# Root earlier in the layer norm, additions behind the attention's maximum, and strips issued by ScalarE

**Profile.** How to read it: one execution, slowest core, us unless ns; L and a number is a source line. 1 busy time by engine, 2 the same in 40 slices (tenths; PEclk the granted TensorE clock), 3 DMA queues, 4 the chain that set the end, 5 groups by cost and what they waited for, 6 DMA issues and landing times.

```text
span 3361.9 us, 72571 instructions; the slowest of 8 cores (3329.6 to 3361.9 us)
## 1 busy us (share of the span) xinstructions
PE 3223.3 (96%) x25728; PEld 1912.6 (57%) x25728; DVE 1778.0 (53%) x3459; ACT 818.2 (24%) x1650; POOL 592.3 (18%) x859
## 2 busy tenths in 40 slices
PE   4899999999999999999999999999979999999999
PEld 4876656565665656566565765656534444444444
DVE  4556655555555655555556555555555444444433
ACT  3543233323233333332332333323221000000000
POOL 2212122212222222212222211002222111100100
PEclk8999999999999999999999999999989999999999
DMA  9558889989998989999998988779987555535543
GB/s 241 168 110 136 149 151 147 148 127 145 151 145 138 151 150 147 139 148 145 146 144 137 152 141 126 110 114 169 213 168 173 180 169 167 166 117 169 166 116 107
DMA packets 867967, 502.95 MB, mean 150 GB/s; under 512 B 675488, under 2 KB 743072, under 8 KB 867616
## 3 DMA queue, kind: packets, MB, share of 16 engines
q1 hardware_dynamic: 792640, 333.12, 51.7%
q0 software_dynamic: 74976, 165.19, 26.1%
HBM read 305.16 MB, written 83.89 MB: 116 GB/s over the span
## 4 chain that ended last, share of the span: by engine, by line
PE 79%; DMA 10%; DVE 4%; issue 3%; SPq 2%; ACT 1%; POOL 1%; DVEq 0%; ACTq 0%; POOLq 0%
PE pj_ps L607 29%; PE pj_ps L612 23%; PE pj_ps L603 11%; DMA pt_big<-p_big 6%; PE o_ps L656 6%; PE s_ps L635 6%; DVE ngm L835 2%; DMA out<-xst 2%; SPq L346 1%; PE o_ps L572 1%; DMA W<-wqkv 1%; PE pj_ps L572 1%; DMA ast<-s_at 1%; ACT xT L726 1%; PE tr_ps L556 1%
## 5 line engine op out<-in xcount | busy, mean ns | idle before, releaser
L607 PE MATMUL pj_ps<-xT,W 128*128 128x512 bf16 x5760 | 1305.4, 380 | 0.0
L607 PEld LDWEIGHTS pj_ps<-xT,W 128*128 128x128 bf16 x5760 | 560.7, 98 | 642.0 <-issue 5.8
L835 DVE TENSOR_REDUCE ngm<-s_ps 128x1 f32<-128x128 f32 (+15 forms) x512 | 661.2, 1291 | 55.0 <-DVE s_ps L833 3.1
L859 DVE SCALAR_TENSOR_TENSOR at_st<-o_ps,rcp,bvt 128x128 f32<-128x128 f32 x512 | 179.0, 350 | 579.7 <-PE o_ps L656 568.8
L742 ACT ACTIVATE p_big<-s_ps,ngm 128x1024 bf16<-128x1024 f32 (+7 forms) x256 | 189.7, 741 | 1127.8 <-DVE ngm L835 1075.4
L612 PE MATMUL pj_ps<-xT 128*128 128x512 bf16 x2048 | 456.7, 384 | 0.0
L603 PEld LDWEIGHTS pj_ps<-W,xT 128*128 128x128 bf16 x7680 | 437.5, 98 | 19.6
L603 PE MATMUL pj_ps<-W,xT 128*128 128x128 bf16 x7680 | 448.4, 219 | 0.0
L612 PEld LDWEIGHTS pj_ps<-xT 128*128 128x128 bf16 x2048 | 202.2, 99 | 244.2 <-issue 11.7
L888 DVE TENSOR_SCALAR y<-pj_ps,mos_sb 128x512 f16<-128x512 f32 x128 | 96.0, 750 | 423.4 <-PE pj_ps L612 422.5
L635 PE MATMUL s_ps<-kT,qT 128*128 128x512 bf16 (+3 forms) x1200 | 301.0, 348 | 10.9 <-ACT p_big L742 10.5
(11 more groups left out here) (71 smaller groups left out, 2064.4 us busy)
## 6 DMA issues: line engine op xcount, KB each, us to landing
W<-wqkv POOLq DMA_DIRECT2D x256, 256.0 KB, 5.2
x_pc<-x SPq DMA_DIRECT2D x64, 512.0 KB, 8.5
s_at<-at_st SPq DMA_DIRECT2D x512, 64.0 KB, 4.0
xp<-x POOLq DMA_DIRECT2D x128, 256.0 KB, 4.0
xT<-wf POOLq DMA_DIRECT2D x128, 256.0 KB, 5.1
xst<-x SPq DMA_DIRECT2D x110, 256.0 KB, 3.4
ast<-s_at SPq DMA_DIRECT2D x110, 256.0 KB, 4.2
out<-xst SPq DMA_DIRECT2D x110, 256.0 KB, 2.5
```

The lines of the kernel that those rows point to most:

```text
L607: ins = pe.matmul(ps[:], W[:, w, k, :], xT[:, 4 * tc:4 * tc + 4, k, :], start=(k == 0), stop=(k == NK - 1))
L835: v.reduce_max(ngm[:, n % 4:n % 4 + 1], s_ps[:, base:base + nl], AXX, negate=True).then_inc(mx_done, 1)
L859: v.scalar_tensor_tensor(at_st[n % 3][:], o_ps[n % 2][:, 0:128], rcp[:, n % 4:n % 4 + 1], bvt[g % 2][:], ALU.mult, ALU.add).then_inc(o_don ...
```

**Timings so far.**

- runs: 3593.01, 3371.66, 3367.28 us; median 3371.66 us
- profiled execution: its time, and its span on the slowest core (7): 3363.46 us, 3361.9 us
- spans of the other cores: 3329.6 to 3347.3 us
- TensorE busy: 3223.3 us, 96%
- VectorE busy: 1778.0 us, 53%
- ScalarE busy: 818.2 us, 24%
- GpSimd busy: 592.3 us, 18%
- last chain of waits: TensorE 79%, DMA 10%, VectorE 4%

**Computes.**

```python
xn = _layernorm(x, axis=-1)                      # x: (8, 2048, 4096) f32
x = x + attn(xn) + ffn(xn)

# attn: 32 query heads, 16 key/value heads, head dim 128, causal
q = (xn @ Wq.T + bq); k = (xn @ Wk.T + bk); v = (xn @ Wv.T + bv)
scores = where(causal, einsum('bgkqd,bkld->bgkql', q, k) * SCALE, -inf)
out = einsum('bgkql,bkld->bgkqd', softmax(scores), v)

# ffn: int8
x_scales = max(abs(xn), axis=-1) / 127.0
x_int8 = clip(round(xn / x_scales), -128, 127)
y = einsum('mk,nk->mn', x_int8, w_int8)          # 4096 x 4096 weights
y = (y * matmul_out_scale).astype(float16)
ffn = y * weight_scale * float16(x_scales)
```

**Change tried.** Three things are changed. In the layer norm, VectorE evacuates a projected tile before it waits for the root (`norm_scalars` is split from `stats` and comes after `evac_tile`), and ScalarE takes the root of the next tile between the second and the third transpose copy, for tiles 6 to 15. In the int8 slots, the scaling to fp16 stays where it was, and the additions come behind the maximum (and the reciprocal of the sum) of the slot's first item. All strips and stores of the int8 slots are issued by ScalarE: beside the items, the strips after the first item's exponential and the store of the slot before after the second's; behind the items, in one loop. GpSimd and SyncE keep the loads of weights, quantised rows and weight scales.

```diff
--- before.py
+++ after.py
@@ -35,7 +35,6 @@
 Q_LOAD = (4, 5, 6, 7, 12, 13, 14, 15)
 Q_NORM = (7, 9, 15, 17)
 Q_ROUND = (20, 22, 24, 26)
-F_POOL = 18
 FFN_ORDER = ([(0, t) for t in range(8)] + [(1, t) for t in range(8)]
              + [(1, t) for t in range(8, 16)] + [(0, t) for t in range(8, 16)]
              + [(nb, t) for nb in range(2, NB) for t in range(NT)])
@@ -249,11 +248,11 @@
         wf_ld = [semaphore(f"wf_ld{i}") for i in range(2)]
         xq_ld = [semaphore(f"xq_ld{i}") for i in range(NT)]
         ws_ld = [semaphore(f"ws_ld{i}") for i in range(2)]
-        st_ld = [semaphore(f"st_ld{i}") for i in range(4)]
+        st_ld = [semaphore(f"st_ld{i}") for i in range(2)]
         xa_done = semaphore("xa")
         f_done = semaphore("f")
         r_done = semaphore("r")
-        out_st = [semaphore(f"out_st{i}") for i in range(4)]
+        out_st = [semaphore(f"out_st{i}") for i in range(2)]
 
         block = ec(nc.Block())
 
@@ -272,40 +271,6 @@
 
         def at_ready(n, j):
             return 16 * ((n - j) // 3 + 1)
-
-
-        def st_sem(sems, f):
-            return sems[f % 2] if f < F_POOL else sems[2 + f % 2]
-
-        def nth(f):
-            return f // 2 + 1 if f < F_POOL else (f - F_POOL) // 2 + 1
-
-        def wait_strips(eng, f):
-            nb, tt = FFN_ORDER[f]
-            if f == 0:
-                eng.wait_ge(sc_done, 480)
-            if f >= 2:
-                eng.wait_ge(st_sem(out_st, f - 2), 16 * nth(f - 2))
-            if f == 0 or FFN_ORDER[f - 1][0] != nb:
-                n_last = 32 * (4 * (nb % 4) + 3) + 16 * (nb // 4) + 15
-                for j in range(3):
-                    eng.wait_ge(at_sto[j], at_ready(n_last, j))
-
-        def load_strips(eng, f):
-            nb, tt = FFN_ORDER[f]
-            eng.dma_start(out=xst[f % 2][:],
-                          in_=x[tt * 128:(tt + 1) * 128, nb * 512:(nb + 1) * 512]
-                          ).then_inc(st_sem(st_ld, f), 16)
-            eng.dma_start(out=ast[f % 2][:],
-                          in_=s_at[tt * 128:(tt + 1) * 128, nb * 512:(nb + 1) * 512]
-                          ).then_inc(st_sem(st_ld, f), 16)
-
-        def store_out(eng, f):
-            nb, tt = FFN_ORDER[f]
-            eng.wait_ge(r_done, f + 1)
-            eng.dma_start(out=out[tt * 128:(tt + 1) * 128, nb * 512:(nb + 1) * 512],
-                          in_=xst[f % 2][:]).then_inc(st_sem(out_st, f), 16)
-
 
         @block.sync
         def _(sp):
@@ -397,21 +362,8 @@
                     load_ws(0)
                 if n == 480:
                     load_ws(1)
-            for f in range(F_POOL, NB * NT):
-                if f - 2 >= F_POOL:
-                    store_out(sp, f - 2)
-                if f == 25:
-                    load_ws(2)
-                if f == 34:
-                    load_ws(3)
-                if f >= 48 and f % 16 == 2 and f // 16 + 1 < NB:
-                    load_ws(f // 16 + 1)
-                wait_strips(sp, f)
-                load_strips(sp, f)
-            store_out(sp, NB * NT - 2)
-            store_out(sp, NB * NT - 1)
-            for i in range(4):
-                sp.wait_ge(out_st[i], 16 * (F_POOL // 2 if i < 2 else (NB * NT - F_POOL) // 2))
+            for nb in range(2, NB):
+                load_ws(nb)
 
 
         @block.gpsimd
@@ -514,7 +466,7 @@
                         gp.wait_ge(pj_done, 236)
                     for c in range(2 * (h % 2), 2 * (h % 2) + 2):
                         load_xq((h - 464) // 2, c)
-            for f in range(F_POOL + 2):
+            for f in range(18):
                 gp.wait_ge(pj_done, FFN0 + f)
                 if f < 4:
                     for c in range(4):
@@ -522,12 +474,7 @@
                 if 4 <= f < 8:
                     for c in range(4):
                         load_xq(4 + f, c)
-                if f >= 2:
-                    store_out(gp, f - 2)
-                if f < F_POOL:
-                    wait_strips(gp, f)
-                    load_strips(gp, f)
-                if f == F_POOL - 1:
+                if f == 17:
                     gp.wait_ge(pv_done, N_ITEMS)
                     gp.wait_ge(o_done, N_ITEMS)
                     for j in range(3):
@@ -749,6 +696,29 @@
                                    bias=ngm[:, n % 4:n % 4 + 1], accum_out=rs[:, n % 4, 1:2]
                                    ).then_inc(exA_done, 1)
 
+            def load_strips(f):
+                nb, tt = FFN_ORDER[f]
+                if f == 0:
+                    act.wait_ge(sc_done, 480)
+                if f >= 2:
+                    act.wait_ge(out_st[f % 2], 16 * (f // 2))
+                if f == 0 or FFN_ORDER[f - 1][0] != nb:
+                    n_last = 32 * (4 * (nb % 4) + 3) + 16 * (nb // 4) + 15
+                    for j in range(3):
+                        act.wait_ge(at_sto[j], at_ready(n_last, j))
+                act.dma_start(out=xst[f % 2][:],
+                              in_=x[tt * 128:(tt + 1) * 128, nb * 512:(nb + 1) * 512]
+                              ).then_inc(st_ld[f % 2], 16)
+                act.dma_start(out=ast[f % 2][:],
+                              in_=s_at[tt * 128:(tt + 1) * 128, nb * 512:(nb + 1) * 512]
+                              ).then_inc(st_ld[f % 2], 16)
+
+            def store_out(f):
+                nb, tt = FFN_ORDER[f]
+                act.wait_ge(r_done, f + 1)
+                act.dma_start(out=out[tt * 128:(tt + 1) * 128, nb * 512:(nb + 1) * 512],
+                              in_=xst[f % 2][:]).then_inc(out_st[f % 2], 16)
+
             act.wait_ge(const_done, 1)
             sqrt_var(0)
             for tt in range(NT):
@@ -765,14 +735,26 @@
                 norm_piece(tt, 0)
                 norm_piece(tt, 2)
                 for bg in range(4):
+                    if bg == 2 and 5 <= tt < NT - 1:
+                        sqrt_var(tt + 1)
                     evac_x(tt, bg)
-                if tt + 1 < NT:
+                if tt < 5:
                     sqrt_var(tt + 1)
             act.wait_ge(np_done, 2 * NT)
             for n in range(N_ITEMS):
                 exp_part(n, 1)
+                if n % 2 == 0 and n >= 480:
+                    load_strips((n - 480) // 2)
                 if n % 2 == 1:
                     exp_part(n, 0)
+                if n % 2 == 1 and n >= 483:
+                    store_out((n - 483) // 2)
+            for f in range(16, NB * NT):
+                load_strips(f)
+                store_out(f - 1)
+            store_out(NB * NT - 1)
+            act.wait_ge(out_st[0], 16 * (NB * NT // 2))
+            act.wait_ge(out_st[1], 16 * (NB * NT // 2))
 
 
         @block.vector
@@ -790,6 +772,8 @@
                 v.wait_ge(mv_done, tt + 1)
                 v.tensor_scalar(nmean[:, tt:tt + 1], mv[:, 2 * tt:2 * tt + 1], -1.0, None,
                                 ALU.mult).then_inc(nm_done, 1)
+
+            def norm_scalars(tt):
                 v.wait_ge(std_done, tt + 1)
                 v.reciprocal(rstd[:, tt:tt + 1], std[:, tt:tt + 1]).then_inc(rc0_done, 1)
                 v.wait_ge(nm_done, tt + 1)
@@ -876,17 +860,19 @@
                 v.wait_ge(h16_done, t + 1)
                 v.tensor_copy(xs_all[:, t:t + 1], xs16[:, 0:1])
 
-            def add_ffn(f):
-                nb, tt = FFN_ORDER[f]
-                b = FFN_BUF[nb]
-                xs_, as_ = xst[f % 2], ast[f % 2]
+            def scale_ffn(f):
                 v.wait_ge(pj_done, FFN0 + f + 1)
                 if f == 0:
                     v.wait_ge(pv_done, 480)
                 if f >= 1:
                     v.wait_ge(f_done, f)
                 v.tensor_scalar(y16[:], pj_ps[f % 2][:], mos_sb[:, 0:1], None, ALU.mult).then_inc(y_done, 1)
-                v.wait_ge(st_sem(st_ld, f), 32 * nth(f))
+
+            def add_ffn(f):
+                nb, tt = FFN_ORDER[f]
+                b = FFN_BUF[nb]
+                xs_, as_ = xst[f % 2], ast[f % 2]
+                v.wait_ge(st_ld[f % 2], 32 * (f // 2 + 1))
                 v.tensor_tensor(xs_[:], xs_[:], as_[:], ALU.add).then_inc(xa_done, 1)
                 if f == 0 or FFN_ORDER[f - 1][0] != nb:
                     v.wait_ge(ws_ld[b], 16 * FFN_USE[nb])
@@ -908,6 +894,7 @@
                     v.wait_ge(const_ld, 32)
                 if tt >= 5:
                     evac_tile(tt - 5)
+                norm_scalars(tt)
             for tt in range(NT - 5, NT):
                 evac_tile(tt)
             v.wait_ge(na_done, 2 * NT)
@@ -919,7 +906,7 @@
                         if S - 1 < FFN0:
                             evac_slot(S - 1)
                         else:
-                            add_ffn(S - 1 - FFN0)
+                            scale_ffn(S - 1 - FFN0)
                     if 0 <= h - 3 < N_ITEMS:
                         evac_o(h - 3)
                     if h < N_ITEMS:
@@ -928,6 +915,8 @@
                         row_sum(h - 2)
                     for t, c in q_at(Q_NORM, h - 1):
                         absmax(t, c)
```

(2 more changed lines are left out.)

**Effect.** New time over old: 0.9849, so faster.

The changed kernel takes 3316.56 us (median), the kernel before 3371.66 us (median): the ratio is 0.9849, 95% interval 0.9825 to 0.9873, or 51 us less on 3367. The ratio leaves out the runs in which the cores of one die were granted a lower clock (3593.01 us before, 3598.58 us after), and the medians contain them. The prediction was 3322 us, range 3304 to 3346.

The account below looks back on a forecast made before the run. TensorE, busy 96% of the span, was taken to bound the kernel. Layer norm 17, attention's last group 24 and hand-over 7 sum to 48 us off, from 3370 to 3322 us, 8 in 10 between 3304 and 3346.

Parts of the forecast that it names:

- The layer norm: First stage: TensorE's 18.8 us of waits in 11 gaps for tile evacuations mostly go; 17 us off.
- the earlier root: Layer norm: ScalarE's root comes two copies earlier and the copies end about when TensorE is ready; within the 17 us.
- The hand-over of the strips from GpSimd to SyncE at slot 18: Int8 slots: 4.9 us of wait and about 3 us of lowered clock disappear; 7 us off.
- The slots under the attention: Attention's last group under int8 slots: 24.4 us of waits and 7 of slowed matmuls off, 7 on; 24 us off.
- the new wait: Attention's last group: DMA share is 0.84 already, so waits for transposed probabilities come instead; 7 us on.
- the clock: Attention's last group: granted clock falls to 0.89 over 90 us, at most 10 us; slowed matmuls seen add some 7.
- The additions: Int8 slots: additions behind the maximum, together with strips off GpSimd's queue, remove most of the loss; 24 us off together.
- ScalarE's wait for the store: Int8 slots: should fit between exponentials; if stores land after about 10 us, 3442 us. Slower by over 2%: chance 0.03.

**Why the prediction was right in its time, and where a step missed.**

**Main cause.** Two shares make the gain. In the first stage VectorE evacuates a projected tile before it waits for ScalarE's root, and TensorE's 18.8 us of waits for these evacuations are gone; both layer-norm edits alone take 0.9953 of the time before, and the stage ends 17.7 us earlier in the changed kernel. In the int8 slots ScalarE issues strips and stores, so that the strips come earlier and VectorE holds up the attention less; this part alone takes 0.9906, and VectorE's waits for strips in slots 0 to 15 fall from 21.1 to 7.5 us by it. The two multiply to 0.9860, and the full change measures 0.9849 (0.9825 to 0.9873). The place of the additions has no net part in it: alone on the kernel before, moving them took 11 us off slots 0 to 15, but on top of the other two it took off nothing in the traces (152.5 us without it, 155.4 us with it); the timed ratio without it, 0.9877 (0.9833 to 0.9921), does not tell the two kernels apart.

**The layer norm: right.** It was said that TensorE's 18.8 us of waits for tile evacuations would give 17 us; 17.7 us came. The prediction named the earlier root as a second reason, and it is hardly one: VectorE's order alone ends the stage at 198.0 us and leaves 0.7 us of these waits, with the earlier root too it ends at 196.3 us and leaves none, before it ended at 214.5 us. The wait for the root that is left has nothing behind it that TensorE needs soon:

```profile
130.79 0.17 DVE L778 RECIPROCAL rstd<-std 128x1 f32<-128x1 f32 x1 [2.44 <-ACT std L662]
```

(timeline of VectorE, changed kernel). The stretch behind it did not take the gain back: 2164.5 us against 2163.1 with the layer norm changed alone.

**The hand-over of the strips from GpSimd to SyncE at slot 18: right.** Forecast were 4.9 us of wait and about 3 us of lowered clock, which make 8 us and were put down as 7. The six slots from 18 to 24 went from 48.8 to 41.4 us: 4.6 us of waits and 3 us of busy time, at a granted clock of 1.00 where it was 0.93. With the issue alone moved they take 41.4 us too, with the additions alone moved 46.1 us. Before, GpSimd issued 16 loads of rows ahead of the store of slot 16, on which the first strips of SyncE waited. Timeline of GpSimd and SyncE before, core 7:

```profile
2589.33 8.54 POOL L460 DMA_DIRECT2D xq<-s_xqT  x16 [3.46 <-DMA s_at<-at_st]
2597.85 1.08 POOL L306 DMA_DIRECT2D out<-xst  x2
...
2606.74 0.33 SPq L296 DMA_DIRECT2D xst<-x  x1
```

**The slots under the attention: the direction right, the size and one reason missed.** Forecast were 24.4 us of waits for the small items' exponentials and 7 us of slowed matmuls off, 7 us of new waits for transposed probabilities on: 24 us. Measured from the scaling of slot 0 to that of slot 15: 173.3 to 155.4 us, 18 us. Two terms were mis-sized. The first is the new wait: a median of 17 us per core, where it was 3.0 to 7.7 us before, so 11 to 12 us more instead of 7; TensorE's waits of all kinds fell by 13 us, not by 17. The second is the clock: the matmuls of slots 0 to 15 became only 4 us shorter, not 7, and in slots 0 to 8 the granted clock stayed at 0.91 (0.88 before), as TensorE went on pausing there for transposed probabilities. With the additions put back ahead of the maximum the clock in these slots was 0.99 and the matmuls were 7 us shorter, so the 7 us were within reach without the moved additions. One such wait in the changed kernel (core 1; SyncE's issue of the transposes, then TensorE's values):

```profile
2400.33 3.09 SPq L311 DMA_TRANSPOSE pt_big<-p_big  x1
```

```profile
2410.34 0.49 PE L603 MATMUL o_ps<-v,pt_big 128*128 128x128 bf16 x6 [2.10 <-DMA pt_big<-p_big]
2413.50 1.01 PE L603 MATMUL o_ps<-v,pt_big 128*128 128x128 bf16 x8 [2.67 <-DMA pt_big<-p_big]
```

The transpose issued at 2400.33 us was there by 2410.34 us, the values that need it stood, and the scores behind them too. While GpSimd loads weights and rows the transposes land after 6.7 us on this core, later after 3.3 us. That these loads are the cause was shown by spreading the same loads over twice as many slots: slots 0 to 8 shrank from 92.2 to 73.0 us and their transposes landed after 5.2 us instead of 6.3, and slots 8 to 15 grew from 63.2 to 74.1 us and theirs landed after 6.2 us instead of 3.4 (medians of the eight cores).

**The additions: this step failed.** The prediction gave the gain under the attention to two edits together, the additions behind the maximum and the strips off GpSimd's queue. With the additions put back ahead in the changed kernel, slots 0 to 15 take 152.5 us against 155.4 us: 7 us less in the crowded slots 0 to 8, 4 us more in 8 to 15. The move does take away the wait it aims at (24.4 us for `p_sm`, to 0.3 us when moved alone), but waits for transposed probabilities replace it. In the crowded slots the additions behind the maximum cost 3.5 us more of waits and 3.7 us more of busy time at the lower clock. Why the transposes are waited for longer with the additions behind was not tried apart; what the program's order gives, as a guess, is that the second item's maximum, and with it its exponential and its transposes, now stand behind the additions.

**ScalarE's wait for the store, the strongest way to end slower: it did not come.** The fear was a store that lands 10 us after its issue, with ScalarE's exponentials waiting for it. On core 1 it lands after 4.9 us in the crowded slots and 2.1 us over the whole run (medians), now that it is issued on ScalarE's queue, which carries no bulk loads. Timeline of core 1, VectorE's last addition and then ScalarE (ACTq are its DMA issues):

```profile
2394.55 0.69 DVE L884 TENSOR_TENSOR xst<-xst,ast 128x512 f32<-128x512 f32 x1
...
2398.85 0.34 ACTq L719 DMA_DIRECT2D out<-xst  x1
...
2401.99 0.69 ACT L682 ACTIVATE p_sm<-s_ps,ngm 128x512 bf16<-128x512 f32 x1 [1.26 <-DVE ngm L819]
...
2402.68 0.34 ACTq L709 DMA_DIRECT2D xst<-x  x1
2403.05 0.45 ACTq L712 DMA_DIRECT2D ast<-s_at  x1
```

The strips go out as soon as the exponential ends, 3.8 us after the store's issue.

**The time: nearer than its parts, in part by luck.** In the stretches that the change touches the median core gained 43 us (17.7 + 13.4 + 4.5 + 7.4), where 48 us were forecast, and the timed gain of 51 us is above both. The rest lies in the slowest core and in the series of runs, which the prediction said nothing of. The slowest core stood 9 to 17 us above the median core in the four runs that the changed kernel's time rests on, and 5 to 21 us in nine runs of the kernel before in two later series, so the change is not seen to narrow this distance. In those series the kernel before took 3346.90 to 3363.31 us, and in the series with the changed kernel 3359.56 to 3375.47 us. Its median core took 3341 and 3342 us on average in the later series and the changed kernel's 3301 us, some 41 us less; this compares different series and is no ratio.

**What stays open.** Moving the issue to ScalarE makes the store start earlier in the program (6.5 us behind the last addition instead of 10.3) and land sooner (4.4 us instead of 8.1), and the two were not tried apart. Nor was the kind of queue: the profile lists GpSimd's transfers as software_dynamic and ScalarE's as hardware_dynamic. In slots 8 to 15, where neither kernel has bulk loads under way, the store lands after 3.1 us from GpSimd and 2.1 us from ScalarE (medians of the eight cores), so what the kind of queue can be worth there is about 1 us of landing.

The Trainium skill's page "DMA: Bandwidth & Descriptors" says under "Queues, rings and completion order" that each DMA engine takes turns between the queue rows that have work for it. The trace agrees as far as it goes: the store landed after 7.8 us on GpSimd's row with the loads (core 7) and after 4.9 us on ScalarE's row, where only strips and stores are (core 1). The same page, under "Issuing engines are not separate DMA queues", holds that initiating DMAs on several engines saves only the sequencer's time, "usually small relative to the DMA itself". Here the measurement decides otherwise: moving the issue alone gave 0.9906 of the time, and the store's way from its issue to its landing, in which no sequencer's wait is contained, fell from 8.1 to 4.4 us.

**What to carry to other kernels.**

Look for the engine whose queue order makes a bounding engine wait for something it does not need, as VectorE's wait for the root ahead of the evacuation here: moving that wait behind cost nothing and gave 17.7 of the 18.8 us in its rows. Try to keep a transfer that gates a buffer's reuse off the queue of bulk loads, and out of the program order behind them; here the two together took 0.9906 of the time. When a wait in a stretch with a DMA share near 0.9 is removed, expect another wait on DMA for a good part of it, and count the stretch from slot to slot, not by the sum of the old waits. Do not count on the clock coming back with a wait that is replaced by another: in the crowded slots it was 0.88 with 25 us of waits, 0.91 with 16 us and 0.99 with 12.5 us. And an edit that removes the wait it aims at can still be worth nothing beside another that attacks the same wait, so time each part on top of the others.

**What the runs showed of the hardware that I had not expected.**

The same 256 KB store landed after 7.8 and 10.4 us (medians of two kernels' slowest cores) on GpSimd's queue beside bulk loads, and after 4.9 us on ScalarE's with the same loads running; with no loads running, after 2.3 us. A transposing DMA from SBUF to SBUF lands after 6.7 us beside 256 KB loads and 3.3 us without them. In the changed kernel most of TensorE's 16.0 us of waits in slots 0 to 8 are for such transposes (14.6 us), so in this kernel it is they that set the cost of prefetching under the attention.
